# Position network, bias split and the weights of three later stages moved into the first attention stage

**Trace summary.** One profiled execution on the slowest core, in us unless ns is written; L12 is line 12 of the kernel. 1 busy time (PEld: TensorE's weight loads), 2 busy tenths in 40 slices (PEclk: granted clock), 3 DMA queues, 4 the chain that ended last, 5 costly groups with the idle time before them and its releaser, 6 DMA issues. The chain is left out here.

```text
span 2022.9 us, 37847 instructions
## 1 busy us (share of the span) xinstructions
PE 1603.2 (79%) x11029; PEld 1046.3 (52%) x11056; DVE 1411.4 (70%) x3797; ACT 989.1 (49%) x2686; POOL 477.0 (24%) x497
## 2 busy tenths in 40 slices
PE   5999999999975997888894873676767534599998
PEld 3666666666652553555563762565656434244443
DVE  4777777777764665666774437999999865576775
ACT  3666666666651332332331348999999500111111
POOL 0111111111100000000000114988888642000000
PEclk9999999999996998999896996888988866699999
DMA  3111110111109100000561000000000000100000
GB/s 84 32 31 31 31 31 21 31 31 31 31 15 297 39 0 23 1 0 0 174 205 67 0 0 0 1 1 1 1 0 0 11 0 0 48 6 6 11 6 16
DMA packets 69267, 66.54 MB, mean 33 GB/s; under 512 B 5609, under 2 KB 66752, under 8 KB 69184
## 3 DMA queue, kind: packets, MB, share of 16 engines
q1 hardware_dynamic: 66516, 64.00, 10.4%
q10 hardware_dynamic: 2668, 1.62, 0.3%
HBM read 61.42 MB, written 4.19 MB: 32 GB/s over the span
## 5 line engine op out<-in xcount | busy, mean ns | idle before, releaser
L1879 PE MATMUL ss_y_ps<-ss_h,ss_diag 128*128 128x256 f32 x1024 | 265.3, 424 | 132.9 <-ACT sc_dt L1797 93.4
L1879 PEld LDWEIGHTS ss_y_ps<-ss_h,ss_diag 128*128 128x128 f32 x1024 | 216.9, 215 | 181.0 <-issue 90.7
L535 DVE CUSTOM_DVE_ANT_0 x_probs<-x_s_ps,x_mask_b 128x257 f32<-128x257 f32 x512 | 187.3, 423 | 140.6 <-PE x_s_ps L289 140.6
L445 ACT ACTIVATE x_probs<-x_probs,x_neg_max 128x257 f32<-128x257 f32 x512 | 253.6, 498 | 62.9 <-DVE x_neg_max L535 62.9
L1781 ACT ACTIVATE ss_decay<-sc_dt,sc_a 128x256 f32 (+1 forms) x496 | 206.4, 467 | 1.8 <-DVE ss_h L1844 1.8
L1835 DVE SCALAR_TENSOR_TENSOR ss_decay<-ss_decay,ss_h 128x1024 f32<-128x1024 f32 x124 | 152.3, 1229 | 28.5 <-ACT ss_decay L1781 28.2
L1791 ACT ACTIVATE ss_come<-ss_dtu,sc_xd 128x256 f32<-128x256 f32 x384 | 162.7, 502 | 6.6 <-POOL ss_dtu L1737 6.6
L299 PE MATMUL x_pT_ps<-all_ident,x_probs 128*128 128x128 f32 x1024 | 162.4, 282 | 0.6 <-DVE x_pT L542 0.6
L1751 POOL TENSOR_TENSOR ss_diag<-all_ident,sc_xd 128x512 f32<-128x512 f32 x128 | 159.7, 1248 | 11.4 <-PE ss_y_ps L1879 1.4
L542 DVE COPY x_pT<-x_pT_ps 128x512 f32<-128x512 f32 x256 | 161.2, 668 | 0.0
L1844 DVE CUSTOM_DVE_ANT_0 ss_h<-ss_come,ss_decay 128x1024 f32<-128x1024 f32 x124 | 150.0, 1210 | 0.0
(11 more groups left out here) (356 smaller groups left out, 3104.5 us busy)
## 6 DMA issues: line engine op xcount, KB each, us to landing
x_ctx_t<-ctxT SPq DMA_DIRECT2D x48, 514.0 KB, 3.8
kept_ctx_t<-ctxT SPq DMA_DIRECT2D x16, 514.0 KB, 8.2
kept_ctx_n<-ctx SPq DMA_DIRECT2D x16, 512.0 KB, 8.6
x_ctx_n<-ctx SPq DMA_DIRECT2D x16, 512.0 KB, 3.8
all_x<-x SPq DMA_DIRECT2D x4, 512.0 KB, 7.3
x_mid<-all_x SPq DMA_DIRECT2D x32, 64.0 KB, 3.7
all_x<-x_mid SPq DMA_DIRECT2D x4, 512.0 KB, 7.5
out<-all_x SPq DMA_DIRECT2D x8, 256.0 KB, 2.1
```

The lines of the kernel that those rows point to most:

```text
L445: ins = nc.scalar.activation(probs[p][:, n, :], probs[p][:, n, :], ACT.Exp, scale=-1.0, bias=neg_max[p][:, n:n + 1], accum_out=sums[p][:, ...
L535: vec.tensor_tensor_reduce(probs[p][:, n, :], s_ps[:, c, 0:S2], mask_b[:, :], -1.0, -MASKED, ALU.add, ALU.min, neg_max[p][:, n:n + 1]).the ...
L1879: ins = nc.tensor.matmul(y_ps[p][:, 0:DI], diag[q][:, m, :], h[q][:, m, :], start=(q == 0 and m == 0), stop=(q == NQ - 1 and m == NH - 1))
```

**Old kernel.**

| quantity | value |
|---|---|
| time, median of 3 | 2023.03 us |
| span of the profiled execution | 2022.9 us |
| PE / DVE / ACT / POOL busy, share of the span | 79% / 70% / 49% / 24% |
| stretch 0 to 32 us: PE busy, DVE busy | 8.84, 11.68 us |
| stretch 32 to 600 us (attention): PE busy, DVE busy | 534.30, 416.08 us |
| stretch 600 to 637 us (mixer's head): PE busy, DVE busy, granted clock | 8.44, 12.68 us, 0.54 |
| stretch 637 to 794 us (mixer's tiles): PE busy, granted clock | 153.48 us, 0.98 |
| experts' last load, issue to landing | 3.7 us |

**Reference program.**

```python
u = silu(x @ u_w + u_b); v = silu(x @ v_w + v_b)
h_ = pos_idx @ pos_w + pos_b                    # [32, 64]
for w, bb in ((lw0, lb0), (lw1, lb1), (lw2, lb2)):
    h_ = relu(_srms(h_)) @ w + bb
coefs = relu(_srms(h_)) @ out_w + out_b         # [32, 384]
a = concat([coefs[:1], coefs[1:] * decay, coefs[:1]])
tv = irfft(rfft(a, m) * rfft(v, m), m)[:n]      # m = 2n
out = (u * tv) @ o_w + o_b
```

**Patch.**

- The mixer's weights, the experts' weights and the query and key weights of the second cross-attention are loaded by the SyncE program of the first stage, into tensors that live through the whole kernel; the later stages wait on semaphores instead of loading.
- The position network's rounds, on ScalarE, VectorE and TensorE, stand between the first key and value products of the first attention stage, and its filter product in that stage's first tile.
- The bias rows are split on GpSimd after its first two tiles; three small transfers place the parts at the end of the stage.
- The first quarter of x gets its statistics and coefficients first; the other three quarters get theirs between the rounds.

```diff
+def quarter_stats(nc, g, dve, x_in, done, q):
+
+    dve.wait_ge(x_in[q], 16)
+    for t in range(q * QT, (q + 1) * QT):
+        nc.vector.bn_stats(g.bn[:, t, :], g.x[:, t, :]).then_inc(done, 1)
+    dve.wait_ge(done, (q + 1) * QT)
...
+def first_coefficients(nc, g, act, dve, step, w, tiles, base):
+
+    n = base * 9
+    if act is not None:
+        act.wait_ge(step, n + 6)
+        nc.scalar.activation(w[:, 1, tiles], w[:, 0, tiles], ACT.Sqrt).then_inc(step, 1)
+        return
+    m0, v0, m1, v1 = (g.bn[:, tiles, k] for k in (1, 2, 4, 5))
+    nc.vector.tensor_tensor(w[:, 0, tiles], m0, m1, ALU.subtract).then_inc(step, 1)
+    nc.vector.tensor_tensor(w[:, 1, tiles], v0, v1, ALU.add).then_inc(step, 1)
+    nc.vector.tensor_tensor(w[:, 2, tiles], m0, m1, ALU.add).then_inc(step, 1)
+    dve.wait_ge(step, n + 3)
+    nc.vector.scalar_tensor_tensor(w[:, 3, tiles], w[:, 0, tiles], 0.25, w[:, 0, tiles], ALU.mult, ALU.mult).then_inc(step, 1)
+    nc.vector.tensor_scalar(w[:, 1, tiles], w[:, 1, tiles], 1.0 / D, EPS, ALU.mult, ALU.add).then_inc(step, 1)
+    dve.wait_ge(step, n + 5)
+    nc.vector.tensor_tensor(w[:, 0, tiles], w[:, 1, tiles], w[:, 3, tiles], ALU.add).then_inc(step, 1)
+    dve.wait_ge(step, n + 7)
+    nc.vector.reciprocal(g.rstd[:, tiles], w[:, 1, tiles]).then_inc(step, 1)
+    dve.wait_ge(step, n + 8)
+    nc.vector.scalar_tensor_tensor(g.shift[:, tiles], w[:, 2, tiles], -0.5, g.rstd[:, tiles], ALU.mult, ALU.mult).then_inc(step, 1)
+    dve.wait_ge(step, n + 9)
...
+        LINE_LOADS = 9
...
-            for q in range(XQ):
+            def load_x(q):
                 src = g.dram["x"][q * QT * BT:(q + 1) * QT * BT].rearrange("(t b) s d -> (b s) t d", b=BT)
                 sp.dma_start(g.x[:, q * QT:(q + 1) * QT, :], src).then_inc(x_in[q], 16)
+
+            def line_load(dst, src):
+                sp.dma_start(dst, src).then_inc(line_in, 16)
+
+            def mixer_load(dst, src):
+                sp.dma_start(dst, src).then_inc(g.mixer_in, 16)
 
             def load(t, p):
                 sp.dma_start(ctx_t[p][:, :].rearrange("d (b k) -> d b k", b=BT),
                              g.dram["ctxT"][bass.ds(t * BT, BT)].rearrange("b d k -> d b k")).then_inc(ctx_in[p], 16)
 
+            load_x(0)
             load(0, 0)
+            line_load(pos[:, :], g.dram["c_pos"])
+            line_load(pos_w[:, 0, :], g.dram["L0_attn_pos_w"])
+            line_load(pos_w[:, 1, :], row("L0_attn_pos_b"))
+            for n in range(3):
+                line_load(lw[:, n, :], g.dram[f"L0_attn_lw{n}"])
+            line_load(lb[:, :, :].rearrange("a n r -> a (n r)"), g.dram["c_lb"])
+            for q in range(1, XQ):
+                load_x(q)
+            line_load(ffw[:, :], g.dram["L0_attn_out_w"])
+            line_load(ffb[:, :], row("L0_attn_out_b"))
             load(1, 1)
+            sp.dma_start(cdft[:, :, :], g.dram["c_cdft"][:, :, 0:S]).then_inc(row_in, 16)
+            sp.dma_start(row_f[:, 0:E1], row("L0_attn_u_b")).then_inc(row_in, 16)
+            sp.dma_start(row_f[:, E1:2 * E1], row("L0_attn_v_b")).then_inc(row_in, 16)
+            mixer_load(g.w_uv[:, 0, :], g.dram["L0_attn_u_w"])
+            mixer_load(g.w_uv[:, 1, :], g.dram["L0_attn_v_w"])
+            mixer_load(g.w_eo[:, :, :], g.dram["L0_attn_o_w"].rearrange("(c p) n -> p c n", p=P))
+            mixer_load(g.ob[:, :], row("L0_attn_o_b").to_broadcast([P, D]))
+            for b in range(BT):
+                q = slice(b * S, b * S + S)
+                mixer_load(g.dft[q, :, :], g.dram["c_dft"][q, :, q])
+            for n in range(3):
+                mixer_load(g.idft[n * S:(n + 1) * S, :], g.dram["c_idft"][0:S, n, 0:S])
+            for dst, name in ((g.w_g, "gate"), (g.w_u, "up")):
+                sp.dma_start(dst[:, :, :].rearrange("p h n -> p (h n)"), g.dram[f"L0_{name}_T"]).then_inc(g.experts_in, 16)
+            sp.dma_start(g.w_d[:, :, :], g.dram["L0_down_T"].rearrange("(h p) n -> p h n", p=P)).then_inc(g.experts_in, 16)
+            sp.dma_start(g.w_r[:, :], g.dram["L0_ffn_gate_weight_T"]).then_inc(g.experts_in, 16)
+            sp.dma_start(g.spread0[:, :, :].rearrange("r h n -> r (h n)"), g.dram["c_spread0"]).then_inc(g.experts_in, 16)
+            sp.dma_start(g.w_q[:, :], g.dram["L1_xattn_Wq_T"]).then_inc(g.cross_in, 16)
+            sp.dma_start(g.w_k[:, :], g.dram["L1_xattn_Wk"]).then_inc(g.cross_in, 16)
+            sp.dma_start(g.cross_cols[:, 0:1], g.dram["L1_xattn_bq"].rearrange("(p a) -> p a", a=1)).then_inc(g.cross_in, 16)
+            sp.dma_start(g.cross_cols[:, 1:2], g.dram["L1_xattn_bk"].rearrange("(p a) -> p a", a=1)).then_inc(g.cross_in, 16)
             with sp.Fori(0, T // 2 - 1) as i:
                 for p in range(2):
                     sp.wait_ge(v_psum, i * 4 + 2 * p + 2)
                     load(i * 2 + (2 + p), p)
+            sp.wait_ge(row_split, 6)
+            for n in range(3):
+                sp.dma_start(g.uvb[n:n + 1, :], row_p[:, n, :]).then_inc(g.mixer_in, 16)
+            sp.wait_ge(g.mixer_in, 16 * MIXER_LOADS)
...
+            def split_biases():
+
+                gp = nc.gpsimd
+                pool.wait_ge(row_in, 48)
+                gp.memset(g.uvb[:, :], 0.0).then_inc(row_split, 1)
+                gp.tensor_copy(row_p[:, 0, :], row_f[:, :]).then_inc(row_split, 1)
+                pool.wait_ge(row_split, 2)
+                gp.tensor_tensor(row_r[:, 0, :], row_f[:, :], row_p[:, 0, :], ALU.subtract).then_inc(row_split, 1)
+                pool.wait_ge(row_split, 3)
+                gp.tensor_copy(row_p[:, 1, :], row_r[:, 0, :]).then_inc(row_split, 1)
+                pool.wait_ge(row_split, 4)
+                gp.tensor_tensor(row_r[:, 1, :], row_r[:, 0, :], row_p[:, 1, :], ALU.subtract).then_inc(row_split, 1)
+                pool.wait_ge(row_split, 5)
+                gp.tensor_copy(row_p[:, 2, :], row_r[:, 1, :]).then_inc(row_split, 1)
...
+            split_biases()
...
-                if b == 0 and not (isinstance(t, int) and t == 0):
-                    pe.wait_ge(o_sb, t)
+                if b == 0:
+                    if isinstance(t, int) and t == 0:
+                        pe.wait_ge(line, 4 * ROUND + 4)
+                    else:
+                        pe.wait_ge(o_sb, t)
...
+            def line_round(n):
+
+                if n:
+                    pe.wait_ge(line, n * ROUND)
+                else:
+                    pe.wait_ge(line_in, 16 * LINE_LOADS)
+                    pe.wait_ge(prep_dve, 9)
+                width = R0 if n < 4 else E1
+                rhs = [pos_w[:, 0, :], lw[:, 0, :], lw[:, 1, :], lw[:, 2, :], ffw[:, :]][n]
+                bias = [pos_w[:, 1, :], lb[:, 0, :], lb[:, 1, :], lb[:, 2, :], ffb[:, :]][n]
+                mm(o_ps[0:S, 0:width], pos[:, :] if n == 0 else hT[:, :], rhs, start=True, stop=False)
+                mm(o_ps[0:S, 0:width], ones1[:, 0:S], bias, start=False, stop=True).then_inc(line, 1)
+
+            def line_turn(n):
+                pe.wait_ge(line, n * ROUND + 6)
+                tr(pT_ps[1][0:R0, 0:S], hn[:, :], g.ident[0:S, 0:S]).then_inc(line, 1)
+
+            def line_filter():
+                pe.wait_ge(line, 4 * ROUND + 2)
+                pe.wait_ge(row_in, 48)
+                mm(o_ps[0:FR, 0:E1], cdft[:, :, :].rearrange("n m k -> n (m k)"), coef[:, :], start=True, stop=True).then_inc(line, 1)
+
             def tile(t, p, prev, nxt):
                 for u in range(UN):
+                    if u == 3 and not prev:
+                        line_filter()
...
             fill_xnT(0)
+            line_round(0)
             fill_qT(0)
             fill_tails(0, 0)
             fill_vtail(0)
+            line_turn(0)
+            line_round(1)
             pe.wait_ge(q_sb, 1)
             pe.wait_ge(vtail_sb, 1)
             fill_k(0, 0, 0)
+            line_turn(1)
+            line_round(2)
             fill_k(0, 0, 1)
+            line_turn(2)
+            line_round(3)
             fill_v(0, 0, 0)
+            line_turn(3)
+            line_round(4)
...
-            norm_coefficients(nc, g, act, None, ln_step, lnw)
+            def line_norm(n):
+                act.wait_ge(line, n * ROUND + 1)
+                nc.scalar.activation(sq[:, :], o_ps[0:S, 0:R0], ACT.Square, accum_out=ss[:, n:n + 1]).then_inc(line, 1)
+                act.wait_ge(line, n * ROUND + 2)
+                nc.scalar.activation(rr[:, n, 0:1], ss[:, n:n + 1], ACT.Sqrt, scale=1.0 / R0).then_inc(line, 1)
+
+            first_coefficients(nc, g, act, None, ln_step, lnw, slice(0, QT), 0)
             act.wait_ge(w_in, 16 * W_LOADS)
             copy_xnT(0)
+            line_norm(0)
             act.wait_ge(vtail_psum, 1)
             copy_q(0)
+            line_norm(1)
             copy_k(0, 0, 0)
+            line_norm(2)
             copy_k(0, 0, 1)
+            line_norm(3)
+            first_coefficients(nc, g, act, None, ln_step, lnw, slice(QT, T), 1)
...
+                    if u == 3 and not prev:
```

(153 more changed lines are left out.)

2 lines of the change are left out of this document (removed).

**Forecast.** TensorE was taken to bound the attention stage, with every step counting at a stage's head. Terms -34.4 - 1.8 + 6 + 2 - 1.5 = -29.7 us, perhaps 1 us more from the clock, gave 1992.5 us, range 1984 to 2002.

**After the run.** Change in run time: -1.6%.

The changed kernel takes 1989.72 us (median of 4 runs, 1988.08 to 1990.56) against 2022.24 us (2020.8 to 2023.5) for the kernel before on the same chip: 32.5 us less, ratio 0.9842 with a 95% interval of 0.9828 to 0.9856. Timed once more it took 1988.29 us, against 2023.92 us of the kernel before beside it, ratio 0.9826 (0.9810 to 0.9843), 35.6 us less. The profiled execution has a span of 1987.2 us, 35.7 us less than the one of before. Of these, 3.2 us belong to the two executions that were profiled.

What follows compares the result with a forecast made beforehand.

Steps and rivals of the forecast that it cites:

- its main term: Mixer stage's head: only the coefficients stay before the first normalised tile, so 34.4 us leave the path.
- The step for the experts stage: Experts stage's head: the last load lands at about 800.0, four norms would follow by about 798.2; about 1.8 us gained.
- The second cross-attention: Later stage whose query and key weights are loaded early: gives nothing that the prediction counts.
- The price in the first stage: First transpose to first scores: 11.1 us become about 17 with the network's rounds interleaved, plus 6 us.
- The filter product with its copies: First tile of the first attention stage: adds about 2 us.
- The prelude: Before the first transpose at 21.03: about 1.5 us shorter, as the statistics of three quarters leave it.
- though the loads land no earlier: Step within the prelude's 1.5 us: the loads before the first transpose land no earlier than in the old kernel.
- The 1 us for a higher clock at the mixer's start: Mixer tiles no longer start after 37 us of sparse TensorE work and may gain 1 us more.
- The way to the other side: 32 steady attention tiles settle into another engine order, losing 1.2 us apiece: about 2031 us; slower was given 0.03.

**Why the prediction was right.**

The prediction put the time at 1992.5 us, with 29.7 us off the path and 1 more for the clock; taken from 2023.03 us its terms give 1992.3. It became 1989.72 us, 32.5 below the kernel before. The main cause is its main term: the head of the mixer stage, in which no tile was worked on, fell from 37.0 us to 2.2, 34.8 us of the path, because the loads, the position network and the bias split no longer stand between the norm's coefficients and the first norm. The prediction had 34.4.

What filled that head was shown part by part. With only the loads early and the network and split put back, the head took 24.2 us; with only the split put back, 9.4; with nothing put back, 2.2. So of the 34.8 us the wait for 24 loads was 12.8, the network with its filter product 14.8 and the split 7.2, and each waited for the one before. These three shares are differences of successive kernels and add up by construction; that the parts stood in a row is shown by the split, which takes 7.0 us from its first operation to the norm before, in the kernel with only the loads early, and when it stands alone. With the loads alone moved early the kernel took 2003.07 us. With only the eleven weight loads of the mixer put back, the first transpose of the stage waited for the last of them and came 7.2 us after the stage's start and not 2.7, and the median rose by 3.7 us. The Trainium skill, "DMA: Bandwidth & Descriptors", section "Rules for kernel authors", says to issue a transfer early, compute, and wait for it late; the trace agrees: the same eleven loads cost 4.5 us at the head of their stage, and issued some 580 us ahead of it nothing that the traces show (first scores at 33.95 us with them there, 34.10 without).

The step for the experts stage said that its last load, not its norms, held TensorE: 1.8 us. The traces show 1.9 at its head (5.6 to 3.7 us from the stage's start to the first transpose). The second cross-attention was put at nothing and gave 0.8: its first transpose had waited for the last of four small loads until 964.96, 3.4 us after the stage began, and now waits for the norm, 2.7 us after. Both are read from the traces alone; no run put these loads back.

The price in the first stage was predicted as 6 us for the head between the first transpose and the first scores, and is 5.0 (11.1 to 16.1 us). Its rows gave 13.3 us for the network's rounds and wide products, and how much of that would hide was a guess. A round takes 3.2 us there, as a key or value product of 2.1 us stands inside it, and the last two wide products of 1.5 us each follow bare. With network and split put back in the mixer stage this stage ended 5.3 us earlier, which shows the price from the other side.

Two more terms were off in size. The filter product with its copies was to add 2 us to the first tile and added 0.4 in the profiled execution: I had taken it at half speed and on the path, and TensorE had reached full speed in it (0.91 us for 1.59), while VectorE still waited 0.84 us for the next scores after its copy. This small price is in part luck of the execution: in the kernels with only the split or only the mixer's weight loads put back the same product did run at half speed (1.59 us), and from the first scores to the stage's end they took 2.6 and 2.3 us more than the kernel before, against 0.3 here. The prelude was to get 1.5 us shorter and got 3.1, and here a step failed: "though the loads land no earlier". They do. With the old order of the transfers and everything else of the change, VectorE waited for the last load of ScalarE's queue until 16.5 us, and the first transpose came 1.4 us earlier than before, about the 1.5 predicted; with the new order, in which three quarters of x are issued later, it waited until 14.8, and that brought the other 1.7. And the statistics count for more than I thought in the new order: taken whole, they put the first transpose at 23.3 us and not 17.9.

The 1 us for a higher clock at the mixer's start did not come. The granted clock of the first 5 us of tiles is 0.50 of full speed, 1.2 GHz, in both kernels, although TensorE now stands idle for 3.8 us there and not through 37 sparse ones. From the first norm to the next stage's start the mixer's tiles took 157.3 us in both. Windows of the kernel before and then of the changed one; columns: stretch, its length, busy time and count of PE, PEld, DVE, ACT, POOL, granted clock, DMA share, GB/s:

```profile
637.00:642.00 5.00, 4.09 (x8) 1.88 (x8) 0.70 (x3) 2.09 (x4) 0.91 (x2) 0.50 1.10 350
```

```profile
604.40:609.40 5.00, 4.14 (x8) 1.87 (x8) 0.69 (x2) 2.14 (x4) 0.91 (x2) 0.50 1.00 320
```

The way to the other side, another order of the engines in the steady attention tiles, did not happen: from 34.0 to 602.2 us TensorE was busy 534.5 us, before 534.2 from 32.1 to 600.0.

That the total came within 2.8 us owes something to luck. Of the terms, the ones that cost were put too high (6 for 5.0, 2 for 0.4) and two that gain too low (1.5 for 3.1, nothing for 0.8), and only the clock's 1 us went the other way; read from the two traces the whole change is worth 35.7 us and not 30.7. The medians, 32.5 us apart, lie nearer the forecast because the profiled execution of the kernel before was a long one; when both kernels were timed again the medians were 35.6 apart.

**What to carry to other kernels.**

At the head of a stage, where no tile is in flight yet, a wait cost all that reached beyond the coefficients (4.5 of 7.2 us for eleven loads), and parts that stood in a row added up: list what stands between the coefficients and the first tile, and price each part by itself, not the loads alone. Work that depends on no data of the stages before fits into the head of the first stage, where TensorE and VectorE wait for each other anyway: 14.8 us of network with its filter product cost 5.0 to 5.4 there. When transfers are reordered, follow the last load of every queue, also of the queue that was not edited.

**What the runs showed of the hardware.**

- TensorE's step from half to full speed at the kernel's start, read from the durations of equal matmuls (four transposes in 1.11 us, then in 0.66), lay between 37 and 45 us over eight profiles. Between two executions of the same kernel it differed (by 39.4 and at about 41 us), and the stretch from the first scores to the stage's end by 0.5 us. In two variants with the step beyond 44 us that stretch took 2.0 and 2.2 us more. The Trainium skill, "TensorE: Matmul & The Clock Gate", "Part 1: The HAM clock gate", says that the activity check runs free of the kernel's start, so that the number of slow matmuls changes from run to run. The traces agree that the moment changes; in one kernel it moved by more than 1 us, further than the 0.5 us either way that the section gives.
- After 3.8 us in which TensorE stood idle between two stages the granted clock was 0.50 (1.2 GHz) through the next 5 us of dense work, just as after 37 us of sparse work.
- Loads of one engine's queue landed later when another engine's queue was fuller: the identity matrix, the last load that ScalarE issued, was waited for until 16.5 us with all of x issued first and until 14.8 to 15.1 (five profiles) with three quarters of it behind the small loads.
- The stages that no edit touches differed between executions: from the second cross-attention's first exponential to the scan's first output product it took 275.9 to 277.6 us over the eight profiles. A term under 3 us is better read from a position in the trace than from the total.
